# FFN weights cast by GpSimd's loads, eta and bias spread by TensorE, and a new order of the work

**Profiler page.** The page is one execution under the profiler, slowest core; times in us unless marked ns, Lnnn a source line. Parts: engine busy times, 40 slices in busy tenths (PEclk is TensorE's granted clock), DMA queues, the critical chain, the costliest instruction groups (busy, mean ns, idle before and its releaser), DMA issues.

```text
span 124.3 us, 3655 instructions
## 1 busy us (share of the span) xinstructions
PE 118.3 (95%) x1066; PEld 116.2 (93%) x1066; DVE 96.5 (78%) x396; ACT 100.1 (81%) x434; POOL 72.4 (58%) x128
## 2 busy tenths in 40 slices
PE   6999999999999999999999999999999999999960
PEld 6988999999999999999999999999999999888950
DVE  1798899989999788686898579685877787776940
ACT  0699889999998989999887788887688878897740
POOL 6768958887598449755646169614364434274260
PEclk9999999999999999999999999999999999999998
DMA  1574333200000101001010101000100101101112
GB/s 28 157 221 140 100 101 102 71 5 3 0 3 0 26 21 45 0 11 37 0 28 22 42 0 47 3 21 21 47 21 21 42 5 45 27 15 35 29 48 63
DMA packets 10066, 5.14 MB, mean 41 GB/s; under 512 B 928, under 2 KB 10016, under 8 KB 10048
## 3 DMA queue, kind: packets, MB, share of 16 engines
q1 hardware_dynamic: 9112, 4.46, 13.0%
q10 hardware_dynamic: 840, 0.33, 1.0%
q0 software_dynamic: 96, 0.13, 0.3%
HBM read 2.82 MB, written 2.10 MB: 40 GB/s over the span
## 4 chain that ended last, share of the span: by engine, by line
PE 88%; DMA 3%; ACT 2%; ACTq 2%; DVE 1%; issue 1%; POOLq 0%; POOL 0%
PE ps_down L1363 16%; PE ps_ffn L1346 9%; PE ps_ffn L1348 8%; PE ps_y L1308 6%; PE ps_chain L1316 6%; PE ps_y L1320 6%; PE ps_tgn L1380 5%; PE ps_pq L1418 5%; PE ps_tgn L1387 5%; PE ps_pq L1396 4%; PE ps_ffn L1431 3%; PE ps_pq L1410 3%; PE ps_pq L1403 3%; DMA w_rows<-L_attn_Wkv_dram 3%; PE ps_tgn L1374 3%; ACTq L571 1%
## 5 line engine op out<-in xcount | busy, mean ns | idle before, releaser
L339 POOL TENSOR_TENSOR rstd<-meansq,neg_half 128x2 f32<-128x2 f32 (+1 forms) x52 | 35.2, 680 | 41.9 <-ACT squares L472 41.4
L1363 PE MATMUL ps_down<-downT,h 128*128 128x128 f32 x174 | 24.0, 276 | 0.0
L1363 PEld LDWEIGHTS ps_down<-downT,h 128*128 128x128 f32 x174 | 21.6, 192 | 0.4 <-DVE X L976 0.3
L885 DVE SCALAR_TENSOR_TENSOR h<-ps_ffn,silu 128x256 f32<-128x256 f32 x45 | 18.6, 416 | 3.7 <-ACT silu L477 3.5
L477 ACT ACTIVATE silu<-ps_ffn 128x256 f32<-128x256 f32 x45 | 17.1, 385 | 3.6 <-PE ps_ffn L1348 2.6
L1346 PE MATMUL ps_ffn<-x3hi,gateT 128*128 128x256 f32 x45 | 15.8, 352 | 0.2 <-DVE h L885 0.2
L880 DVE SCALAR_TENSOR_TENSOR UT<-ps_chain,neg_c,UT 128x128 f32<-128x128 f32 x31 | 10.7, 346 | 5.5 <-PE ps_chain L1316 4.9
L355 POOL TENSOR_SCALAR xs<-xn 128x256 f32<-128x256 f32 (+1 forms) x17 | 14.0, 829 | 0.3 <-DVE xn L918 0.3
L498 ACT ACTIVATE xn<-X,shift,rstd 128x128 f32<-128x128 f32 x30 | 13.1, 492 | 0.0
L345 POOL TENSOR_TENSOR rstd<-var,neg_half 128x2 f32<-128x2 f32 (+1 forms) x17 | 12.1, 710 | 1.8 <-DVE var L905 1.6
L1308 PE MATMUL ps_y<-UT,TT 128*128 128x128 f32 x64 | 12.8, 282 | 0.0
(11 more groups left out here) (157 smaller groups left out, 347.3 us busy)
## 6 DMA issues: line engine op xcount, KB each, us to landing
out_dram<-X SPq DMA_DIRECT2D x30, 64.0 KB
X<-L_attn_x_dram SPq DMA_DIRECT2D x29, 64.0 KB
gate_i<-L_ffn_w_gate_dram SPq DMA_DIRECT2D x1, 192.0 KB, 3.3
up_i<-L_ffn_w_up_dram SPq DMA_DIRECT2D x1, 192.0 KB, 3.4
down_i<-L_ffn_w_down_dram SPq DMA_DIRECT2D x1, 192.0 KB, 3.5
X<-L_attn_x_dram POOLq DMA_DIRECT2D x2, 64.0 KB, 3.1
out_dram<-X ACTq DMA_DIRECT2D x2, 64.0 KB
X<-L_attn_x_dram ACTq DMA_DIRECT2D x1, 64.0 KB
```

The lines of the kernel that those rows point to most:

```text
L339: g.tensor_tensor(rstd[i][:, cols], meansq[i][:, cols], neg_half[:, js], ALU.pow).then_inc(rstd_done[i], 1)
L885: v.scalar_tensor_tensor(out=h[ffn_buffer(c)][t][:], in0=tile_bank(c, t)[:, GC:2 * GC, :], scalar=QSCALE * QSCALE * SQRT_D, in1=silu[ffn_b ...
L1363: last = mm(down_rows(c, j), h[ffn_buffer(c)][t][:, j, :], downT[:, t, :], start=(t == 0), stop=(t == HT - 1))
```

**Old kernel.**

- time, median of 3: 125.97 us
- the profiled execution: 126.02 us, its span 124.3 us
- TensorE products, weight loads: busy 118.3 us (95%), 116.2 us (93%)
- VectorE, ScalarE, GpSimd: busy 96.5 us (78%), 100.1 us (81%), 72.4 us (58%)
- granted TensorE clock: 0.995 of full speed on the mean
- chain that ended last: TensorE 88%, DMA 3%, ScalarE 2%

**Reference program.**

```python
def step(W, inp):                       # attention: a scan of 256 steps
    xt, vt = inp                        # v = x @ Wkv[d:].T + bkv[d:]
    y = xt @ W.T
    err = y - vt
    gW = (2.0 / (b * d)) * (err.T @ xt)
    return (W - eta * gW, y)
# FFN: int32 weights, dequantized by 1/127; HIDDEN = 384, DIM = 128
wg, wu, wd = (w.astype(f32) / 127 for w in (w_gate, w_up, w_down))
ffn = (silu(x @ wg.T) * (x @ wu.T)) @ wd.T

x = x + layernorm(attn(layernorm(x)))   # x: (16, 256, 128) float32
x = x + layernorm(ffn(layernorm(x)))
```

**Modification.** The three FFN weight tensors are loaded by GpSimd's queue straight into float32 tiles, which casts them on the way; the int32 tiles, the casts on VectorE and their semaphore go. eta is loaded as one element and the bias as one row of 128, both on SyncE's queue, and two products with a row of ones bring them into columns of ps_down. One more constant is filled. The lists of all engines are in a new order; TensorE has 10 keep_warm products instead of 14.

```diff
 # SyncE
-            sp.dma_start(b_col[:], bkv[0, D:2 * D].rearrange("(p o) -> p o", o=1)).then_inc(attn_params_loaded, 16)
+            sp.dma_start(eta_one[:], eta).then_inc(eta_loaded, 16)
+            sp.dma_start(b_row[:], bkv[:, D:2 * D]).then_inc(eta_loaded, 16)
...
-            sp.dma_start(gate_i[:], w_gate.rearrange("(t p) d -> p t d", p=P)).then_inc(gate_loaded, 16)
-            sp.dma_start(up_i[:], w_up.rearrange("(t p) d -> p t d", p=P)).then_inc(up_loaded, 16)
-            sp.dma_start(down_i[:], w_down).then_inc(down_loaded, 16)
 # GpSimd
+            def load_ffn(i):
+                if i == 0:
+                    pool.dma_start(gate_f[:], w_gate.rearrange("(t p) d -> p t d", p=P)).then_inc(gate_loaded, 16)
+                elif i == 1:
+                    pool.dma_start(up_f[:], w_up.rearrange("(t p) d -> p t d", p=P)).then_inc(up_loaded, 16)
+                else:
+                    pool.dma_start(down_f[:], w_down).then_inc(down_loaded, 16)
...
+            load_ffn(0)
             rstd_of_x(0)
             rstd_of_x(1)
+            load_ffn(1)
+            rstd_of_x(2)
+            load_ffn(2)
+            i_plus_nt(0)
+            rstd_of_x(3)
+            i_plus_nt(1)
+            rstd_of_x(4)
             shift_xn(0)
-            rstd_of_x(2)
-            i_plus_nt(0)
-            i_plus_nt(1)
-            rstd_of_x(3)
-            rstd_of_x(4)
...
 # ScalarE
-            act.dma_start(eta_col[:], eta.partition_broadcast(P)).then_inc(eta_loaded, 16)
...
+            evict_xt(0)
             scale_masks()
-            evict_xt(0)
             sum_weights()
             evict_xt(1)
-            shift_weights()
             write_xn(2)
             evict_nsq(0)
-            copy_ut()
-            evict_nsq(1)
+            shift_weights()
             evict_xt(2)
             write_xn(3)
-            copy_wvt()
+            evict_nsq(1)
...
 # VectorE
+            v.memset(ones[:], 1.0).then_inc(consts, 1)
...
             def scale_eta():
-                dve.wait_ge(eta_loaded, 16)
-                v.tensor_scalar(neg_c[:], eta_col[:], -2.0 / (BATCH * D), None, ALU.mult).then_inc(c_scaled, 1)
+                dve.wait_ge(spread_psum, 1)
+                v.tensor_scalar(neg_c[:], ps_down[:, 0, 0:1], -2.0 / (BATCH * D), None, ALU.mult).then_inc(c_scaled, 1)
+                v.tensor_scalar(b_spread[:], ps_down[:, 1, 0:1], BIAS_SCALE, None, ALU.mult).then_inc(b_scaled, 1)
...
-            def cast_weights(i):
-                dve.wait_ge((gate_loaded, up_loaded, down_loaded)[i], 16)
-                src, dst = ((gate_i, gate_f), (up_i, up_f), (down_i, down_f))[i]
-                v.tensor_copy(dst[:], src[:]).then_inc(ffn_float, 1)
 # TensorE
+            def spread_params():
+                pe.wait_ge(consts, 6)
+                pe.wait_ge(eta_loaded, 2 * 16)
+                mm(ps_down[:, 0, 0:1], ones[:], eta_one[:], start=True, stop=True)
+                mm(ps_down[:, 1, 0:1], b_row[:], ones[:, 0:1], start=True, stop=True).then_inc(spread_psum, 1)
...
-            keep_warm(11)
+            keep_warm(8)
+            spread_params()
             x_transposed(0)
             keep_warm(1)
-            x_transposed(1)
             gram(0)
+            x_transposed(1)
             keep_warm(1)
-            gram(1)
-            keep_warm(1)
-            setup(0)
             n_squared(0)
-            setup(1)
-            n_squared(1)
+            gram(1)
             x_transposed(2)
...
```

More of the change, by code:

```diff
@@ L379, in _ @@
             shift_xn(4)
-            rstd_of_x(7)
-            inverse_root(0, 3)
             shift_xn(5)
             i_plus_nt(5)
+            inverse_root(0, 3)
+            rstd_of_x(7)
+            shift_xn(6)
+            inverse_root(1, 2)
             rstd_of_x(8)
-            inverse_root(1, 2)
-            shift_xn(6)
+            i_plus_nt(6)
+            inverse_root(2, 2)
+            inverse_root(1, 3)
             shift_xn(7)
-            i_plus_nt(6)
-            inverse_root(1, 3)
@@ L390, in _ @@
-            inverse_root(2, 2)
             rstd_of_x(9)
+            shift_xn(8)
+            inverse_root(2, 3)
+            inverse_root(0, 4)
+            i_plus_nt(7)
             rstd_of_x(10)
-            inverse_root(2, 3)
             inverse_root(3, 2)
-            i_plus_nt(7)
-            shift_xn(8)
+            i_plus_nt(8)
+            rstd_of_x(11)
+            inverse_root(3, 3)
             shift_xn(9)
-            rstd_of_x(11)
-            inverse_root(0, 4)
-            inverse_root(3, 3)
@@ L401, in _ @@
-            i_plus_nt(8)
+            shift_xn(10)
+            rstd_of_x(12)
             inverse_root(4, 2)
[L403 to L406, removed]
             i_plus_nt(9)
             inverse_root(5, 2)
+            inverse_root(1, 4)
             rstd_of_x(13)
+            inverse_root(4, 3)
+            i_plus_nt(10)
             shift_xn(11)
+            inverse_root(6, 2)
+            shift_xn(12)
+            shift_xn(13)
@@ L411, in _ @@
+            i_plus_nt(11)
+            inverse_root(5, 3)
+            inverse_root(7, 2)
+            inverse_root(2, 4)
+            inverse_root(6, 3)
             rstd_of_x(14)
[L412 to L415, removed]
+            inverse_root(3, 4)
+            inverse_root(7, 3)
             rstd_of_x(15)
[L417 to L420, removed]
@@ L624, in _ @@
-            evict_xt(6)
+            evict_nsq(5)
+            evict_e(1, 1)
+            ffn_weights(1)
+            take_y(1, 0)
+            evict_xt(6)
+            evict_kt(3)
+            evict_kt(4)
+            write_xn(7)
+            evict_e(2, 0)
+            ffn_weights(2)
+            take_y(1, 1)
+            evict_x3hi(0)
+            evict_nsq(6)
+            evict_q(5)
+            evict_e(2, 1)
+            take_y(2, 0)
+            evict_xt(7)
+            silu_tile(0, 0)
             write_xn(8)
-            take_y(2, 0)
@@ L627, in _ @@
-            evict_e(2, 1)
-            evict_q(5)
-            silu_tile(0, 0)
+            evict_e(3, 0)
+            take_y(2, 1)
             square_x2(1)
             silu_tile(0, 1)
-            evict_nsq(6)
-            evict_e(3, 0)
-            take_y(2, 1)
             silu_tile(0, 2)
+            evict_e(3, 1)
             evict_kt(5)
-            evict_xt(7)
+            take_y(3, 0)
+            evict_nsq(7)
+            take_y(3, 1)
+            evict_e(4, 0)
             evict_x3hi(1)
@@ L667, in _ @@
-            silu_tile(2, 2)
+            write_xn(10)
+            square_x2(3)
             evict_e(5, 1)
             evict_kt(7)
+            silu_tile(2, 0)
+            evict_xt(9)
             take_y(5, 0)
+            take_y(5, 1)
+            silu_tile(2, 1)
+            evict_e(6, 0)
             square_ffn(1)
+            evict_q(8)
+            write_xn(11)
+            silu_tile(2, 2)
+            evict_e(6, 1)
+            evict_x3hi(3)
+            evict_nsq(9)
+            take_y(6, 0)
@@ L672, in _ @@
+            evict_kt(8)
+            evict_xt(10)
+            take_y(6, 1)
+            silu_tile(3, 0)
+            evict_e(7, 0)
             square_x2(4)
-            silu_tile(3, 0)
-            evict_e(6, 0)
             silu_tile(3, 1)
[L676 to L679, removed]
             write_xn(12)
+            evict_q(9)
+            evict_nsq(10)
+            evict_e(7, 1)
             silu_tile(3, 2)
+            evict_xt(11)
@@ L682, in _ @@
             evict_x3hi(4)
-            take_y(6, 0)
-            evict_e(6, 1)
+            take_y(7, 0)
+            write_xn(13)
+            evict_kt(9)
             square_x2(5)
-            evict_kt(8)
             silu_tile(4, 0)
+            take_y(7, 1)
+            silu_tile(4, 1)
+            evict_e(8, 0)
+            evict_nsq(11)
             square_ffn(2)
[L689 to L693, removed]
@@ L713, in _ @@
-            evict_x3hi(6)
-            square_x2(7)
+            square_x2(6)
+            silu_tile(4, 2)
+            evict_x3hi(5)
             evict_e(8, 1)
@@ L717, in _ @@
             take_y(8, 0)
-            silu_tile(6, 0)
-            square_ffn(4)
-            silu_tile(6, 1)
+            square_x2(7)
+            square_ffn(3)
+            silu_tile(5, 0)
+            silu_tile(5, 1)
             evict_nsq(12)
             evict_e(9, 0)
+            evict_q(11)
             take_y(8, 1)
-            evict_q(11)
+            silu_tile(5, 2)
+            evict_x3hi(6)
+            write_xn(14)
+            evict_xt(13)
+            square_ffn(4)
+            silu_tile(6, 0)
@@ L725, in _ @@
+            evict_kt(11)
+            silu_tile(6, 1)
+            write_xn(15)
             silu_tile(6, 2)
+            evict_e(9, 1)
             evict_x3hi(7)
-            evict_xt(13)
+            square_x2(8)
             take_y(9, 0)
             square_ffn(5)
-            evict_e(9, 1)
             silu_tile(7, 0)
-            evict_kt(11)
-            square_x2(8)
+            silu_tile(7, 1)
```

(458 more changed lines are left out.)

415 lines of the change are left out of this document (136 added, 279 removed).

**Effect.** Change in run time: +1.9%.

The changed kernel takes 128.31 us, the median of 4 runs (127.88 to 129.27), against 125.98 us: the ratio is 1.0192, with a 95% interval of 1.0169 to 1.0215. It is 2.3 us slower, and its runs lie 1.4 us apart, where those of the kernel before lie within 0.32 us.

A forecast was written before the change was run, and what follows sets the result against it. TensorE bounds almost all the kernel, ScalarE's evictions the opening. ScalarE +0.7 us, some 0.3 won back by VectorE, GpSimd +0.1 and the late gap -0.2 were summed to +0.3 us: 126.2 against 125.97 us, range 124.8 to 127.6 us.

The forecast's parts named there:

- slower the likelier side: Whole kernel: chances 0.45 slower, 0.37 faster and 0.18 within 0.2%.
- what goes: Opening: three VectorE casts (0.40 us each, 1.2 us), a 128-line eta load on ScalarE's queue and some keep_warm products disappear.
- ScalarE's evictions: First 12 us: the opening is bound by the chain of evictions on ScalarE, not by products; no separate size.
- the strongest way to a faster kernel: Opening: transposes and grams replace keep_warm products, TensorE reaches its unbroken stretch 1 us earlier; 124.9 us, no chance of its own.
- Masks behind the XT copy: Opening, ScalarE: two mask passes of 0.40 us, overlapped so far, come behind the XT copy and delay what follows by 0.7 us.
- 0.3 us off again for VectorE: Opening: VectorE's lighter load wins back some 0.3 us of the 0.7 us added on ScalarE.
- GpSimd's loads: Opening: three 192 KB loads, 0.75 to 1.5 us each, ahead of roots and I plus N; up to +0.5 us, 0.1 taken.
- The late gap: Late in the kernel: TensorE's one gap, waiting for h, saves 0.2 us if the new order closes it.

**Why the prediction was wrong.**

The prediction forecast 126.2 us in a range of 124.8 to 127.6 us, slower the likelier side. The side was right, the size and the main cause were not: the kernel took 128.31 us. That the side came out was in the main luck, as 1.5 of the 2.3 us come from a cause that none of its terms holds. (Its sum, +0.7, -0.3, +0.1 and -0.2 us, gives 126.27 us; it wrote 126.2.)

The main cause is TensorE's clock. In the changed kernel TensorE works at half rate, the lower of its two levels, until about 12.5 us, in the kernel before until about 7 us; at the half rate four passes of a Gram product take 0.91 us instead of 0.45 us. With 11 warming products at the start instead of 8, and nothing else changed, the changed kernel took 126.6 us, 0.8 us above the kernel before that ran beside it: 1.5 of the 2.3 us come back. The kernel before with 8 instead of 11 lost 1.15 us. The Trainium skill, in "TensorE: Matmul & The Clock Gate", Part 1, says that half rate is TensorE's default until activity releases it, and that the number of slow products at the start differs between runs of one kernel. The traces agree: two executions that issued the same instructions up to 5 us stand at different rates there, with 0.43 and 0.22 us for the same pair of passes.

Point by point:

- The step that failed is that the keep_warm products were listed among what goes and priced at nothing, since the opening was held to be bound by ScalarE's evictions, "not by products". In the changed kernel the chain of the opening is TensorE alone from 1.06 us to beyond 16 us. The prediction even named transposes and Gram products in the place of keep_warm products as the strongest way to a faster kernel (124.9 us). The rows that it went by had the clock at 1.00 throughout, and that column doesn't show the low rate of the start; the number of passes in each window (19 and 26 before, 12 and 16 after) and the time of one do.
- Masks behind the XT copy, +0.7 us: the prediction put the masks' two passes on the path of ScalarE and took 0.3 us off again for VectorE. The masks did start 0.8 us later (6.40 against 5.60 us), and with the clock up they stand in the chain, so this path exists. But with 11 products the opening was then only about 0.16 us behind the kernel before (the N squared of unit 2 ended at 12.36 us, with 0.57 us of products still to come that the kernel before had already done when its own ended, at 12.77 us). The term was too large by that, though the two executions aren't quite alike: in the one with 11 products the clock rose at about 5 us, in the kernel before at 7 us. That the new order moves other work of ScalarE out of the way would explain it, and was not shown.
- GpSimd's loads, estimated at 0.75 to 1.5 us each and put into the sum at 0.1 us: issue took 0.81, 0.83 and 0.63 us. Moved alone, in the old order, they cost 0.76 us, by a root and a shift of GpSimd's that came late. In the new order they cost nothing that can be seen: with the loads put back and the clock up it took 126.44 to 126.98 us, with GpSimd's loads and the clock up 126.4 to 126.8 us, each about 0.8 us above the kernel before that ran beside it.
- The late gap, -0.2 us: it closed, but another opened: TensorE waits 0.3 us for a result that VectorE writes late (down(13, 0) for write_result). Nothing was gained.

About 0.8 us stays with the clock up (126.6 against 125.81 us by the medians, 0.5 us by the profiled spans). At k_transposed(16), a product late in the kernel, the changed kernel with 11 products is 0.49 us behind (107.38 against 106.89 us), though the opening left it 0.16 us behind; where TensorE, busy throughout, loses the other 0.3 us was not found.

**What to carry to other kernels.**

Products that only keep TensorE busy have a price when they go, even where they stand in its idle time: count what the stretch behind them costs at half rate, and look at the passes in a stretch and the time of one pass rather than at the busy share. A stream that was long enough in one order isn't known to be so in another: 11 products kept all 21 runs of the old order short, and in the new order, with the old loads, three of six were long; why was not shown. So run a changed opening several times: a wide spread between runs (1.4 us here against 0.32 us) is a sign that the moment of the rise differs. Loads that GpSimd issues take its own time at the place where they stand in its list, 0.6 to 0.8 us each here, so they belong where no root is waiting.

**What the runs showed of the hardware.**

- The granted clock of the profile reads 1.00 in the first microseconds although TensorE is at half rate (two passes took 0.43 us up to 12.5 us in the changed kernel, and 0.22 us behind that); it showed 0.50 only when the clock had risen and fallen again (9 to 11 us in the changed kernel with the loads put back).
- The moment of the rise is not a property of the program: with the same instructions up to 5 us, the pairs of the spread took 0.51 and 0.43 us in one execution and 0.33 and 0.22 us in another. With eleven warming products none of the 21 timed runs of the kernel before stood out (125.67 to 126.24 us); in the new order with the loads put back three of six did. There the rate was low until almost 14 us in the profiled execution, with TensorE busy for all of the 9 us from 4 to 13 us.
- In one execution the clock fell again after a stretch in which TensorE was busy for 2.47 of 3 us and 0.66 of the next, and was back only between 11 and 12 us. In two others, of nearly the same kernel, it was busy for 2.52 and 2.50 of the same 3 us and 0.71 and 0.62 of the next, and the rate stayed up: these shares don't tell whether it falls.
- A product of one column has no smaller price here than one of 128: at the low rate the two passes of the eta spread took 0.51 us, those of the bias spread 0.43 us and a keep_warm pair 0.43 us; at the full rate the bias spread took 0.22 us, as a keep_warm pair did.
- GpSimd's issue of a load hardly grows with its size: 0.73 us for 64 KB, 0.63 to 0.83 us for 192 KB with a cast.
